# A whole two-layer network on one core: the modulation of both layers moved into the layer-0 program, and its zero stores to ScalarE's queue

## The chip, the core and the metric

The kernel runs on one core of a Trainium2 chip: TensorE, VectorE (DVE in the rows), ScalarE (ACT), GpSimd (POOL), SyncE (SP, which here only issues DMAs), and 16 DMA engines that move data between DRAM and on-chip memory. The metric is device microseconds from start to end of one execution.

## The reference

x has 4,096 tokens of D = 256 numbers, all float32. Each layer first turns a small vector c into six rows of 256, and these modulate everything in the layer:

```
mod = (silu(c) @ wmod).reshape(1, 6, 1, 256)
sa, ca, ga, sb, cb, gb = (mod[:, i] for i in range(6))
ga = (2 * (ga >= 0) - 1) * maximum(abs(ga), 0.25)      # gb likewise
h = layernorm(x) * (1 + ca) + sa
x = x + ga * attention(h)
h = layernorm(x) * (1 + cb) + sb
x = x + gb * mixture_of_experts(h)
```

Layer 0's attention is linear with a decay over blocks of 128 tokens (K and Q are sigmoids), and its mixture has 8 experts of which each token takes the best two by a softmax. Layer 1 has other attention and another mixture; its code is not touched by the change.

## The kernel before

The program is a row of stages, each a block with one instruction stream per engine and a barrier at its end: `setup`, `fronts`, `experts_pass`, and then layer 1. The prediction names the first two.

`setup` is the modulation of both layers. SyncE loads c, all of wmod for both layers (3 MB, one DMA), Wv transposed, Wo of layer 0, and Wo and bias of layer 1. ScalarE waits for all six loads and takes silu. TensorE multiplies: rows (the products with 512 columns, silu spread over 128 partitions), columns (the same numbers turned, one per partition, products with one column), and Wv·Wo. Each float32 product is two records in the profile. VectorE makes the gates `ga`, `gb` from the rows, writes `modc` (shift and scale as columns), `wv0` (Wv·Wo times the gate), and the layer-1 weights with their gate folded in.

`fronts` is layer 0 up to the routing of tokens to experts. It works on 8 chunks of 512 tokens in a software pipeline: step s handles chunk s (`a`: K, Q, V), s − 1 (`b`: attention), s − 2 (`c`: second layer norm and router), s − 3 (`r`: softmax and the best two) and s − 4 (`q`: positions). For chunk a, `normalise(0, a)` writes xh1, TensorE transposes it (L349), ScalarE and VectorE write one half each of hT with the modulation (L456, L586), TensorE makes K and Q (L380), ScalarE the four sigmoids (L469), TensorE V (L398). GpSimd computes the reciprocal roots (`rstd_of`, L308 and L310), scales the experts' second weights `w2` by the gate (L327; SyncE loads them, stores them to `w2s` and loads the next two), and at `q` scatters the tokens of a chunk by eight indirect DMAs into the DRAM buffer `xs` (L322). `xs` has 34,816 rows, and all of it must be zero before the first scatter: VectorE sets a tile `zeros` of 128x4352, and SyncE stores it 16 times (L289), 2,176 KB each. These stores stand on SyncE's queue behind the loads of x, and the stores of w2s stand behind them:

```
for i in range(ZDMAS):
    sp.dma_start(rows[i], zeros[:]).then_inc(zero_stored, 16)
for e in range(E0):
    sp.wait_ge(w2_scaled, e + 1)
    sp.dma_start(d["w2s"][:, e], w2[:, e % 2]).then_inc(w2_stored, 16)
    if e + 2 < E0:
        sp.wait_ge(w2_stored, 16 * e + 16)
        sp.dma_start(w2[:, e % 2], d["w2"][:, e + 2]).then_inc(w2_loaded[e % 2], 16)
```

Ahead of its first step VectorE takes the statistics of chunks 0 and 1 of x, so it waits for both; TensorE and ScalarE wait for all small constants (`loaded`). A chunk of x comes from DRAM in rows of 1 KB. The order on each engine is the order of the code, and semaphores set the rest. At its end VectorE makes the table of experts by some 18 small operations (to L650).

Of the kernel before, what the change touches and what calls it, by code (L numbers as in the profile page):

```python
# [18 lines left out]
ALU = mybir.AluOpType  # L19
# [75 lines left out]
def setup(nc, d, s):  # L95

    with ExitStack() as ctx:
        sb = lambda n, sh, dt=F32: ctx.enter_context(nc.sbuf_tensor(n, sh, dt))
        sem = lambda n: ctx.enter_context(nc.semaphore(n))
        psum = [ctx.enter_context(nc.psum_tensor(f"set_ps{i}", [P, 512], F32)) for i in range(8)]  # L100
        wmod = sb("wmod", [P, 2, KH, 6 * D])
        cvec = sb("cvec", [P, 2, KH])
        silu_c = sb("silu_c", [P, 2, KH])
        silu_rep = sb("silu_rep", [P, 2, KH, P])
        wvT = sb("wvT", [P, KH, D])
        wo0 = sb("wo0", [P, KH, D])
        raw = sb("gate_raw", [P, 4, D])
        sign = sb("gate_sign", [P, 4, D])
        size = sb("gate_size", [P, 4, D])
        loaded, silu_done, rep_done, mod_done, cols_done = (sem(x) for x in  # L110
            ("mod_loaded", "silu_done", "rep_done", "mod_done", "cols_done"))
        raw_done, sign_done, gates_done, wv_done, fold_done = (sem(x) for x in
            ("raw_done", "sign_done", "gates_done", "wv_done", "fold_done"))
        with nc.Block() as block:
            @block.sync
            def _(sp):
# [4 lines left out]
            @block.scalar  # L121
            def _(act):
                act.wait_ge(loaded, 96)
                nc.scalar.activation(silu_c[:], cvec[:], ACT.Silu).then_inc(silu_done, 1)

            @block.tensor
            def _(pe):
                pe.wait_ge(rep_done, 1)
                for layer in range(2):
                    for n in range(3):  # L130
                        for k in range(KH):
                            last = nc.tensor.matmul(psum[3 * layer + n][:], silu_rep[:, layer, k, :],
                                                    wmod[:, layer, k, n * 512:(n + 1) * 512],
                                                    start=k == 0, stop=k == KH - 1)
                last.then_inc(mod_done, 1)
                for layer in range(2):
                    for i, m in enumerate((0, 1, 3, 4)):
                        for h in range(KH):
                            col = (layer * 4 + i) * KH + h
                            for k in range(KH):  # L140
                                last = nc.tensor.matmul(
                                    psum[6][:, col:col + 1],
                                    wmod[:, layer, k, m * D + h * P:m * D + (h + 1) * P],
                                    silu_c[:, layer, k:k + 1], start=k == 0, stop=k == KH - 1)
                last.then_inc(mod_done, 1)
                for h in range(KH):
                    for k in range(KH):
                        last = nc.tensor.matmul(psum[7][:, h * D:(h + 1) * D], wvT[:, k, h * P:(h + 1) * P],
                                                wo0[:, k, :], start=k == 0, stop=k == KH - 1)
                last.then_inc(wv_done, 1)  # L150

            @block.vector
            def _(v):
                v.wait_ge(silu_done, 1)
                nc.vector.tensor_copy(silu_rep[:].rearrange("p a b c -> p (a b) c"),
                                      merged(silu_c[:]).unsqueeze(2).to_broadcast([P, 2 * KH, P])).then_inc(rep_done, 1)
                v.wait_ge(mod_done, 1)

                nc.vector.tensor_copy(raw[:, 0, :], psum[1][:, 0:D])
                nc.vector.tensor_copy(raw[:, 1, :], psum[2][:, D:2 * D])  # L160
                nc.vector.tensor_copy(raw[:, 2, :], psum[4][:, 0:D])
                nc.vector.tensor_copy(raw[:, 3, :], psum[5][:, D:2 * D])
                nc.vector.tensor_copy(s["sb1"][:], psum[4][:, D:2 * D])
                nc.vector.tensor_scalar(s["cb1"][:], psum[5][:, 0:D], 1.0, None, ALU.add).then_inc(raw_done, 1)
                v.wait_ge(raw_done, 1)

                nc.vector.tensor_scalar(sign[:], raw[:], 0.0, 2.0, ALU.is_ge, ALU.mult)
                nc.vector.tensor_scalar(size[:], raw[:], -1.0, None, ALU.mult).then_inc(sign_done, 1)
                v.wait_ge(sign_done, 1)
                nc.vector.tensor_tensor(size[:], size[:], raw[:], ALU.max).then_inc(sign_done, 1)  # L170
                v.wait_ge(sign_done, 2)
                nc.vector.tensor_scalar(size[:], size[:], 0.25, None, ALU.max).then_inc(sign_done, 1)
                v.wait_ge(sign_done, 3)
                nc.vector.scalar_tensor_tensor(s["gates"][:].rearrange("p a b -> p (a b)"), merged(sign[:]), -1.0,
                                               merged(size[:]), ALU.add, ALU.mult).then_inc(gates_done, 1)
                v.wait_ge(mod_done, 2)
                nc.vector.tensor_copy(s["modc"][:], psum[6][:, 0:16]).then_inc(cols_done, 1)
                v.wait_ge(cols_done, 1)
                for i in (1, 3, 5, 7):
                    nc.vector.tensor_scalar(s["modc"][:, KH * i:KH * i + KH], s["modc"][:, KH * i:KH * i + KH], 1.0, None, ALU.add)  # L180
                v.wait_ge(gates_done, 1)
                v.wait_ge(wv_done, 1)
                for h in range(KH):
                    nc.vector.scalar_tensor_tensor(s["wv0"][:, h, :], psum[7][:, h * D:(h + 1) * D], 1.0 - DECAY,
                                                   s["gates"][:, 0, :], ALU.mult, ALU.mult)
                for k in range(KH):
                    nc.vector.tensor_tensor(s["wo1"][:, k, :], s["wo1"][:, k, :], s["gates"][:, 2, :], ALU.mult)
                nc.vector.tensor_tensor(s["bo1"][:], s["bo1"][:], s["gates"][:, 2, :], ALU.mult)
                nc.vector.tensor_copy(s["gb1"][:], s["gates"][:, 3, :]).then_inc(fold_done, 1)
                v.wait_ge(fold_done, 1)  # L190

def sem_maker(nc, prefix, handles):
    def sem(name):
        handles.append(nc.alloc_semaphore(prefix + name))
# [2116 lines left out]
```

## Time and profile before

| | |
|---|---|
| time, median of 3 | 2,633.72 us (2,627.93 to 2,634.74) |
| profiled execution | 2,628.4 us, its span 2,626.7 us |
| TensorE busy | 2,439.3 us (93%) |
| ScalarE, VectorE, GpSimd busy | 1,498.7, 904.8, 411.2 us |
| DMA | 233.78 MB, mean 89 GB/s |
| first DMA of `fronts` | 42.17 us |
| first DMA of `experts_pass` | 317.65 us |

The span is from the first to the last instruction; windows are given in us from its start. A row of the timeline merges instructions of the same kind that follow each other. "SPq" rows are DMA issues: their length is how long SyncE was held by the issue, not how long the data took; that is the time to landing.

### The profile page before, as it was taken

To read this page: it belongs to the slowest core of one execution; us is meant where nothing else is said; L and a number is where in the kernel's file an instruction comes from. 1 tells how busy PE (TensorE), PEld (TensorE's weight loads), DVE (VectorE), ACT (ScalarE), POOL (GpSimd) and SP (SyncE) were. 2 spreads that over 40 slices of the span, in tenths; PEclk is the share of its full clock that TensorE was granted. 3 is DMA by queue.
4 is the path that set the end of the run, shared out by engine and by line. 5 is a ranking of instruction groups with operands and counts; after the bars stand their busy time and mean duration, and the time that the engine had idled before them with its cause. 6 is when DMAs were issued, how large, how long until landed. Compare 5 with 4: busy or idle time off the path is not lost.

```text
span 2626.7 us, 36340 instructions
## 1 busy us (share of the span) xinstructions
PE 2439.3 (93%) x13932; PEld 1475.4 (56%) x13932; DVE 904.8 (34%) x2010; ACT 1498.7 (57%) x2160; POOL 411.2 (16%) x442
## 2 busy tenths in 40 slices
PE   5989399996978879999999999999999999999999
PEld 3768288884546653222222222222226888888888
DVE  3656322223748783201311130112123333334332
ACT  0323022221536668999999999999995322322331
POOL 1144500004614431000100010010010000000000
PEclk8999599997989989999999999999999999999999
DMA  5952376662202343211321131011003000000000
GB/s 181 430 204 83 119 252 234 233 234 85 78 23 88 108 144 91 68 33 41 99 59 43 50 94 42 19 34 58 15 5 149 25 25 0 25 25 25 25 9 8
DMA packets 109760, 233.78 MB, mean 89 GB/s; under 512 B 17268, under 2 KB 55412, under 8 KB 106756
## 3 DMA queue, kind: packets, MB, share of 16 engines
q1 hardware_dynamic: 103444, 214.68, 24.4%
q0 software_dynamic: 6144, 16.79, 2.1%
q8 instruction: 111, 1.82, 0.3%
q14 instruction: 61, 0.50, 0.1%
HBM read 133.89 MB, written 97.58 MB: 88 GB/s over the span
## 4 chain that ended last, share of the span: by engine, by line
PE 35%; ACT 24%; issue 7%; DVE 4%; POOL 1%; DVEq 0%; ACTq 0%; POOLq 0%
ACT pq_prob L1851 23%; PE pq_ps L1723 6%; PE pq_ps L1706 5%; PE pq_ps L1707 5%; PE pq_ps L1708 5%; PE pq_ps L1621 4%; PE pq_ps L1603 3%; PE pq_ps L1479 1%; POOL pq_prob L1455 1%; PE pq_ps L1525 1%; PE pq_ps L1681 1%; PE pq_ps L1732 1%; DVE pq_headsq L1979 0%; PE pq_ps L1548 0%; DVE pq_xh L1965 0%
## 5 line engine op out<-in xcount | busy, mean ns | idle before, releaser
L1851 ACT ACTIVATE pq_prob<-pq_ps 128x1024 f32<-128x1024 f32 (+3 forms) x1152 | 986.9, 1126 | 31.3 <-PE pq_ps L1603 25.3
L1621 PE MATMUL pq_ps<-pq_prob,s_vx 128*17 128x512 f32 (+3 forms) x4608 | 568.9, 566 | 11.3 <-POOL pq_prob L1455 9.2
L1603 PEld LDWEIGHTS pq_ps<-pq_qst,pq_kst 50*128 50x128 f32 x2304 | 207.7, 184 | 568.2 <-ACT pq_prob L1851 523.9
L1603 PE MATMUL pq_ps<-pq_qst,pq_kst 50*128 50x512 f32 (+3 forms) x2304 | 491.7, 466 | 17.1 <-ACT pq_prob L1851 13.2
L1455 POOL TENSOR_SCALAR_AFFINE_SELECT pq_prob<-pq_prob 128x512 f32<-128x512 f32 x128 | 86.0, 672 | 889.4 <-ACT pq_prob L1851 889.4
L2017 DVE RECIPROCAL pq_out_n<-pq_den 128x512 f32<-128x512 f32 x32 | 107.3, 3352 | 279.2 <-DMA pq_den<-den 279.2
L2011 DVE COPY pq_o_sb<-pq_ps 128x512 f32<-128x512 f32 x32 | 21.9, 686 | 494.7 <-PE pq_ps L1621 494.4
L1621 PEld LDWEIGHTS pq_ps<-pq_prob,s_vx 128*17 128x17 f32 x4608 | 76.5, 95 | 158.8 <-issue 127.3
L763 ACT ACTIVATE ex_hid<-ex_u,ex_w 128x256 f32<-128x256 f32 x78 | 32.7, 470 | 216.6 <-PE ex_u L724 216.6
L1883 ACT ACTIVATE f_ha<-pq_ps 128x512 f32<-128x512 f32 x96 | 57.4, 598 | 158.3 <-PE pq_ps L1708 158.1
L724 PE MATMUL ex_u<-ex_xT,ex_w 128*128 128x256 f32 x624 | 142.1, 381 | 0.0
L737 PE MATMUL ex_d<-ex_w,ex_hid 128*128 128x256 f32 x624 | 140.9, 379 | 0.0
L2176 DVE SCALAR_TENSOR_TENSOR s_xres<-pq_ps,pq_f_we,s_xres 128x192 f32<-128x192 f32 x128 | 47.3, 412 | 259.4 <-PE pq_ps L1723 259.4
L737 PEld LDWEIGHTS ex_d<-ex_w,ex_hid 128*128 128x128 f32 x624 | 118.6, 190 | 16.1
L724 PEld LDWEIGHTS ex_u<-ex_xT,ex_w 128*128 128x128 f32 x624 | 116.4, 192 | 14.4
L875 POOL DMA_INDIRECT lk_yg<-xs,s_pos x64 | 61.9, 966 | 329.6 <-POOLq L203 311.2
L774 DVE TENSOR_SCALAR ex_hid<-ex_u,ex_w 128x256 f32<-128x256 f32 x78 | 34.1, 479 | 159.6 <-PE ex_u L724 159.6
L1723 PE MATMUL pq_ps<-f_downs,f_hb 128*128 128x192 f32 x512 | 85.8, 326 | 0.0
L1723 PEld LDWEIGHTS pq_ps<-f_downs,f_hb 128*128 128x128 f32 x512 | 83.5, 190 | 0.7
L1883 ACT ACTIVATE f_hc<-pq_ps 128x512 f32<-128x512 f32 x48 | 28.7, 598 | 86.1 <-PE pq_ps L1708 86.0
L1707 PE MATMUL pq_ps<-f_pA,f_wrest 128*128 128x512 f32 x192 | 74.8, 390 | 0.0
L1706 PE MATMUL pq_ps<-f_pA,f_wrest 128*128 128x512 f32 x192 | 74.8, 389 | 0.0
(331 smaller groups left out, 3598.3 us busy)
## 6 DMA issues: line engine op xcount, KB each, us to landing
xs<-l_zeros SPq DMA_DIRECT2D x16, 2176.0 KB, 49.3
ex_w<-w2s SPq DMA_DIRECT2D x39, 640.0 KB, 5.8
ex_w<-in_w SPq DMA_DIRECT2D x39, 514.0 KB, 3.8
ex_xt<-xs SPq DMA_DIRECT2D x39, 256.0 KB, 2.7
xs<-ex_y SPq DMA_DIRECT2D x39, 256.0 KB, 2.5
kT<-pq_turned SPq DMA_DIRECT2D x8, 1024.0 KB, 4.3
qT<-pq_turned SPq DMA_DIRECT2D x8, 1024.0 KB, 4.1
pq_kst<-kT SPq DMA_DIRECT2D x64, 128.0 KB, 2.9
```

The costliest lines, as they stand in the source:

```text
L724: last = nc.tensor.matmul(ps_u[2 * (n % 2) + j // 2][:, j % 2, :], w1[:, n % WR, k * H0 + j * P:k * H0 + (j + 1) * P], xT[:, n % 2, k, :], ...
L737: last = nc.tensor.matmul(ps_d[n % 2][:, t, :], hid[:, n % 2, k, t * P:(t + 1) * P], w2[:, n % WR, k * D:(k + 1) * D], start=k == 0, stop= ...
L1455: nc.gpsimd.affine_select(out=blk, in_=blk, compare_op=ALU.is_ge, fill=0.0, base=0, pattern=[[0, GH], [1, P]], channel_multiplier=-1).then ...
L1603: last = nc.tensor.matmul(ps[:, 2 * pair_of[m] + a, q0:], kst[g % 2][64 * a:64 * a + 50, pair, kc * CH + j * P:kc * CH + (j + 1) * P], qst ...
L1621: last = nc.tensor.matmul(ps[32 * h:32 * h + VW, 6 + u % 2, q0:], vx[:, kc, j, (g * GH + h) * VW:(g * GH + h + 1) * VW], prob[:, n % RING, ...
L1706: nc.tensor.matmul(up_ps[u % 4], weight(name, 0, k, j), parts[src][:, 0, k, :], start=k == 0, stop=False)
L1707: nc.tensor.matmul(up_ps[u % 4], weight(name, 1, k, j), parts[src][:, 0, k, :], start=False, stop=False)
L1708: last = nc.tensor.matmul(up_ps[u % 4], weight(name, 0, k, j), parts[src][:, 1, k, :], start=False, stop=k == kt - 1)
L1723: last = nc.tensor.matmul(down_ps[p][:, t % 2, :], plain[src][:, k, t * P:(t + 1) * P], downs[:, e, k, :], start=k == 0, stop=k == HT - 1)
L1851: nc.scalar.activation(prob[:, n % RING, 2 * pair:2 * pair + 2, q0:], ps[:, 2 * pair_of[m]:2 * pair_of[m] + 2, q0:], ACT.Exp).then_inc(exp ...
L1883: nc.scalar.activation(plain[dst][:, j, :], up_ps[u % 4], ACT.Silu if fn == "silu" else ACT.Gelu).then_inc(act_read, 1)
L2017: nc.vector.reciprocal(out_n[:], den[:]).then_inc(rec_ready, 1)
```

## The change

`setup` is gone, with its block. Layer 0's part of the modulation stands in `fronts` ahead of the first step, in pieces: SyncE loads wmod by column blocks in the order of use and mixes them with x (first the attention's shift and scale, then chunk 0 of x, then the gates, Wv and Wo, the constants, chunk 1 of x, the router's shift and scale). The columns of the router's shift and scale (`columns((3, 4))`) are made in step 0 between the sigmoids and V. Layer 1's part comes behind the last step: TensorE makes rows and columns, VectorE gates and folds, while GpSimd still scatters. The 16 zero stores are issued by ScalarE ahead of its first step; GpSimd sets the tile. TensorE's Wv·Wo and VectorE's folds are those of `setup`. GpSimd scales w2 after `rstd_of`, and VectorE makes the positions ahead of the second normalisation. There is one scatter semaphore for each of four buffers.

```diff
-def setup(nc, d, s):
...
-                for dst, src in ((cvec, d["cvec"]), (wmod, d["wmod"]), (wvT, d["wvT"]), (wo0, d["wo0"]),
-                                 (s["wo1"], d["wo1"]), (s["bo1"], d["bo1"])):
-                    sp.dma_start(dst[:], src).then_inc(loaded, 16)
...
             @block.sync
+                sp.dma_start(cvec[:], d["cvec"]).then_inc(c_loaded, 16)
+                sp.dma_start(wmod[:, :, 0:2 * D], d["wmod"][:, 0, :, 0:2 * D]).then_inc(ab_loaded, 16)
                 sp.dma_start(X[:, 0], x_dram[:, 0]).then_inc(x_loaded[0], 16)
+                sp.dma_start(s["ident"][:], d["ident"]).then_inc(loaded, 16)
+                for m in (2, 5):
+                    sp.dma_start(wmod[:, :, m * D:(m + 1) * D], d["wmod"][:, 0, :, m * D:(m + 1) * D]).then_inc(gate_loaded, 16)
+                sp.dma_start(wvT[:], d["wvT"]).then_inc(v_loaded, 16)
+                sp.dma_start(wo0[:], d["wo0"]).then_inc(v_loaded, 16)
                 for dst, src in small:
                     sp.dma_start(dst[:], src).then_inc(loaded, 16)
-                for c in range(1, NC):
+                sp.dma_start(X[:, 1], x_dram[:, 1]).then_inc(x_loaded[1], 16)
+                sp.dma_start(wmod[:, :, 3 * D:5 * D], d["wmod"][:, 0, :, 3 * D:5 * D]).then_inc(de_loaded, 16)
+                for c in range(2, NC):
                     sp.dma_start(X[:, c], x_dram[:, c]).then_inc(x_loaded[c], 16)
                 for e in range(2):
                     sp.dma_start(w2[:, e], d["w2"][:, e]).then_inc(w2_loaded[e], 16)
-                sp.wait_ge(zero_set, 1)
-                rows = d["xs"].rearrange("(i p r) n -> i p (r n)", p=P, r=ZROWS)
-                for i in range(ZDMAS):
-                    sp.dma_start(rows[i], zeros[:]).then_inc(zero_stored, 16)
+                sp.dma_start(s["wo1"][:], d["wo1"]).then_inc(fold_loaded, 16)
+                sp.dma_start(s["bo1"][:], d["bo1"]).then_inc(fold_loaded, 16)
+                sp.wait_ge(cols_done, 2)
+                sp.wait_ge(rows_done, 1)
+                sp.dma_start(wmod[:], d["wmod"][:, 1]).then_inc(one_loaded, 16)
...
             @block.gpsimd
+                g.memset(zeros[:], 0.0).then_inc(zero_set, 1)
...
-                    e = step - 1
-                    if 0 <= e < E0:
-                        g.wait_ge(w2_loaded[e % 2], 16 * (e // 2 + 1))
...
                     if live(a + 2):
                         rstd_of(0, a + 2)
                     if live(b):
                         rstd_of(1, b)
+                    e = step - 1
+                    if 0 <= e < E0:
+                        g.wait_ge(gates_ready, 1)
+                        g.wait_ge(w2_loaded[e % 2], 16 * (e // 2 + 1))
...
             @block.tensor
+                columns((0, 1), bank[6][:, 0:4])
+                rows_of(2, 1, bank[3][:, 0:D])
+                rows_of(5, 1, bank[3][:, D:2 * D]).then_inc(rows_done, 1)
...
                     if live(a):
                         pe.wait_ge(hT_act, a + 1)
                         pe.wait_ge(hT_dve, a + 1)
...
+                    if a == 0:
+                        pe.wait_ge(cols_kept, 1)
+                        pe.wait_ge(sig_done, 4)
+                        pe.wait_ge(wv_ready, 1)
+                        pe.wait_ge(de_loaded, 16)
+                        columns((3, 4), bank[4][:, 0:4])
                     if live(a):
                         pe.wait_ge(sig_done, 4 * a + 2)
...
+                layer = 1
+                pe.wait_ge(one_loaded, 16)
+                pe.wait_ge(rep_done, 2)
+                pe.wait_ge(x1_ready, 2 * NC)
+                pe.wait_ge(state_ready, TILES * NC)
+                rows_of(2, 1, bank[3][:, 0:D])
+                rows_of(5, 1, bank[3][:, D:2 * D]).then_inc(rows_done, 1)
+                rows_of(3, 2, bank[4][:]).then_inc(one_rows, 1)
+                columns((0, 1), bank[2][:, 0:4])

             @block.scalar
-                act.wait_ge(loaded, 16 * len(small))
+                act.wait_ge(c_loaded, 16)
+                nc.scalar.activation(silu_c[:], cvec[:], ACT.Silu).then_inc(silu_done, 1)
+                act.wait_ge(zero_set, 1)
+                rows = d["xs"].rearrange("(i p r) n -> i p (r n)", p=P, r=ZROWS)
+                for i in range(ZDMAS):
+                    act.dma_start(rows[i], zeros[:]).then_inc(zero_stored, 16)
+                act.wait_ge(loaded, 16 * len(small) + 16)
+                act.wait_ge(cols_ready, 1)
...
             @block.vector
-                v.memset(zeros[:], 0.0).then_inc(zero_set, 1)
+                spread_silu(0)
+                keep_columns(1, 0, bank[6][:, 0:4])
                 v.wait_ge(x_loaded[0], 16)
                 stats_of(0, 0)
                 normalise(0, 0)
+                keep_gates(0)
+                v.wait_ge(wv_done, 1)
...
+                spread_silu(1)
                 v.wait_ge(x_loaded[1], 16)
                 stats_of(0, 1)
...
                     if live(q):
                         carry_over(q)
+                        positions(q)
                     if live(c):
                         normalise(1, c)
...
+                    if a == 0:
+                        keep_columns(2, 4, bank[4][:, 0:4])
...
                 done(nc.vector.tensor_copy(s["table"][:], tab[:]))
+                keep_gates(1)
+                v.wait_ge(one_rows, 1)
...
+                keep_columns(3, 8, bank[2][:, 0:4])
...
```

The new functions that it calls:

```
def columns(ms, to):
    for i, m in enumerate(ms):
        for h in range(KH):
            for k in range(KH):
                last = nc.tensor.matmul(to[:, i * KH + h:i * KH + h + 1], wmod[:, k, m * D + h * P:m * D + (h + 1) * P],
                                        silu_c[:, layer, k:k + 1], start=k == 0, stop=k == KH - 1)
    last.then_inc(cols_done, 1)

def rows_of(m, n, to):
    for k in range(KH):
        last = nc.tensor.matmul(to, silu_rep[:, k, :], wmod[:, k, m * D:(m + n) * D], start=k == 0, stop=k == KH - 1)
    return last
```

`keep_gates(layer)` copies the two gate rows out of the matmul bank and makes the gates by five VectorE operations of 512 columns, as `setup` did at 1,024; `keep_columns` copies four columns and adds 1 to two of them; `spread_silu` repeats silu over 128 columns.

## Rows read from the trace of the kernel before

**Rows 1.** The page, part 2: busy tenths of the DMA engines in 40 slices

```profile
DMA  5952376662202343211321131011003000000000
```

**Rows 2.** Windows: length, busy us of the engines, TensorE clock, DMA share, GB/s

```profile
0.00:42.17 42.17, 24.85 (x96) 16.53 (x96) 9.45 (x23) 1.49 (x2) 0.19 (x4) 0.92 0.25 96
42.17:160.00 117.83, 99.10 (x452) 72.11 (x452) 61.30 (x171) 34.51 (x50) 20.61 (x23) 0.92 0.95 381
317.65:2626.70 2309.05, 2199.28 (x12780) 1290.78 (x12780) 738.80 (x1407) 1429.09 (x2058) 304.14 (x332) 0.98 0.23 74
```

**Rows 3.** Timeline of the modulation stage: start us, us, engine, line, what

```profile
14.76 12.68 PE L132 MATMUL set_ps<-wmod,silu_rep 128*128 128x512 f32 x24 [14.76 <-DVE silu_rep L155]
...
27.28 8.71 PE L141 MATMUL set_ps<-silu_c,wmod 128*128 128x1 f32 x64
...
35.85 3.76 PE L148 MATMUL set_ps<-wo,wvT 128*128 128x256 f32 x8
```

**Rows 4.** Timeline around the start of the layer-0 program

```profile
42.17 0.39 SPq L279 DMA_DIRECT2D s_xres<-in_x  x1
42.33 0.53 POOL L303 MEMSET l_state<- 128x512 f32 x1
...
43.15 3.69 DVE L572 MEMSET l_zeros<- 128x4352 f32 x1 [1.47 <-PEq L114]
...
52.88 0.78 ACT L456 ACTIVATE l_hT<-l_ps,s_modc 128x512 f32<-128x512 f32 x1 [38.63 <-PE l_ps L349]
...
54.62 9.78 PE L380 MATMUL l_ps<-l_hT,l_wkq 128*128 128x512 f32 x16 [0.99 <-DVE l_hT L586]
54.70 20.27 SPq L289 DMA_DIRECT2D xs<-l_zeros  x11
...
75.01 23.42 SPq L289 DMA_DIRECT2D xs<-l_zeros  x5
```

**Rows 5.** Source line 289, the zero stores: issue to landing

```profile
DMA to landing us min/median/max: 14.9/49.3/54.5
```

**Rows 6.** DMA in 0:6, in 44:52 and in 100:140 us

```profile
DMA packets 200, 1.38 MB, mean 230 GB/s; under 512 B 144, under 2 KB 144, under 8 KB 144
...
DMA packets 2761, 2.40 MB, mean 300 GB/s; under 512 B 692, under 2 KB 2633, under 8 KB 2761
...
DMA packets 1112, 17.19 MB, mean 430 GB/s; under 512 B 124, under 2 KB 124, under 8 KB 124
```

**Rows 7.** Waits of 130:340 us, and the starts of hT on VectorE

```profile
POOL l_w L327 <- DMA l_w<-in_w: 33.8, 1, 33.8
...
DVE l_xh L503 <- POOL l_rstd L310: 13.8, 1, 13.8
...
144.80 0.81 DVE L586 TENSOR_SCALAR l_hT<-l_ps,s_modc 128x512 f32<-128x512 f32 x1
...
180.30 0.81 DVE L586 TENSOR_SCALAR l_hT<-l_ps,s_modc 128x512 f32<-128x512 f32 x1
...
205.85 0.81 DVE L586 TENSOR_SCALAR l_hT<-l_ps,s_modc 128x512 f32<-128x512 f32 x1
```

**Rows 8.** Timeline of step 0: last sigmoid and the V products

```profile
64.24 3.62 PE L398 MATMUL l_ps<-s_wv,l_hT 128*128 128x256 f32 x16
...
64.44 0.69 ACT L469 ACTIVATE l_kqT<-l_ps,l_bkq 128x512 f32<-128x512 f32 x1 [1.03 <-PE l_ps L380]
```

**Rows 9.** Timeline of the end of the layer-0 program

```profile
288.50 1.06 PE L440 MATMUL l_ps<-l_mask,l_before 128*128 128x32 f32 x4 [4.42 <-DVE l_mask L537]
...
296.62 0.19 DVE L650 CAST s_table<-l_tab 1x78 uint32<-1x78 f32 x1
...
307.04 0.96 POOL L322 DMA_INDIRECT xs<-l_xh,s_pos  x1 [0.30 <-issue]
```

**Rows 10.** DMA in 621.9:622.2 us: queue, packets, MB, share of 16 engines

```profile
q1 hardware_dynamic: 77, 0.08, 71.6%
q0 software_dynamic: 13, 0.05, 43.1%
```

More of the change, by code:

```diff
@@ L91, in merged @@
     return ap.rearrange("p a b -> p (a b)")
-def setup(nc, d, s):
[L97 to L116, printed above, removed]
-                for dst, src in ((cvec, d["cvec"]), (wmod, d["wmod"]), (wvT, d["wvT"]), (wo0, d["wo0"]),
-                                 (s["wo1"], d["wo1"]), (s["bo1"], d["bo1"])):
-                    sp.dma_start(dst[:], src).then_inc(loaded, 16)
[L121 to L190, printed above, removed]
@@ L224, in fronts @@
         halfneg = sb("halfneg", [P, TILES])
-        zeros = sb("zeros", [P, ZROWS * D])
+        wmod = sb("wmod", [P, KH, 6 * D])
+        cvec = sb("cvec", [P, 2, KH])
+        silu_c = sb("silu_c", [P, 2, KH])
+        silu_rep = sb("silu_rep", [P, KH, P])
+        wvT = sb("wvT", [P, KH, D])
+        wo0 = sb("wo0", [P, KH, D])
+        gate_raw, gate_sign, gate_size = (sb(n, [P, 2 * D]) for n in ("gate_raw", "gate_sign", "gate_size"))
         w2 = sb("w2", [P, 2, W2ROW])
@@ L267, in fronts @@
              "pos_ready", "zero_stored", "w2_scaled", "w2_stored", "tab_seq"))
+        (c_loaded, ab_loaded, gate_loaded, de_loaded, v_loaded, fold_loaded, one_loaded, silu_done, rep_done, cols_done, cols_kept, cols_ready,
+         rows_done, raw_ready, signed, sized, gates_ready, wv_done, wv_ready, one_rows, one_kept, one_ready) = (sem(x) for x in
+            ("c_loaded", "ab_loaded", "gate_loaded", "de_loaded", "v_loaded", "fold_loaded", "one_loaded", "silu_done", "rep_done", "cols_done", "cols_kept",
+             "cols_ready", "rows_done", "raw_ready", "signed", "sized", "gates_ready", "wv_done", "wv_ready", "one_rows", "one_kept", "one_ready"))
         x_loaded = [sem(f"x_loaded{c}") for c in range(NC)]
[L269 removed]
+        w2_loaded = [sem(f"w2_loaded{i}") for i in range(2)]
+        scattered = [sem(f"scattered{i}") for i in range(XR)]
         X = s["xres"]
[L271 removed]
+        small = ((wkq, d["wkq"]), (bkq, d["bkq"]), (maskT, d["maskT"]), (dcol, d["dcol"]),
                  (wg, d["wg0"]), (iota, d["iota"]), (before, d["before"]), (bio, d["bio"]), (iow, d["iow"]))
@@ L567, in turn2 @@
                     v.wait_ge(trans2_done, 2 * c + 2)
+                    if c == 0:
+                        v.wait_ge(cols_ready, 2)
                     if c:
@@ L575, in _ @@
                 normalise(0, 0)
+                keep_gates(0)
+                v.wait_ge(wv_done, 1)
+                v.wait_ge(gates_ready, 1)
+                for h in range(KH):
+                    last = nc.vector.scalar_tensor_tensor(s["wv0"][:, h, :], bank[4][:, h * D:(h + 1) * D], 1.0 - DECAY, s["gates"][:, 0, :],
+                                                          ALU.mult, ALU.mult)
+                last.then_inc(wv_ready, 1)
+                spread_silu(1)
                 v.wait_ge(x_loaded[1], 16)
                 stats_of(0, 1)
-                v.wait_ge(loaded, 16 * len(small))
+                v.wait_ge(loaded, 16 * len(small) + 16)
                 nc.vector.tensor_scalar(carry[:, 0, :], iota[:], float(STRIDE), None, ALU.mult).then_inc(carried, 1)
@@ L650, in _ @@
                 done(nc.vector.tensor_copy(s["table"][:], tab[:]))
+                keep_gates(1)
+                v.wait_ge(one_rows, 1)
+                nc.vector.tensor_copy(s["sb1"][:], bank[4][:, 0:D])
+                nc.vector.tensor_scalar(s["cb1"][:], bank[4][:, D:2 * D], 1.0, None, ALU.add).then_inc(one_kept, 1)
+                keep_columns(3, 8, bank[2][:, 0:4])
+                v.wait_ge(gates_ready, 2)
+                v.wait_ge(fold_loaded, 32)
+                for k in range(KH):
+                    nc.vector.tensor_tensor(s["wo1"][:, k, :], s["wo1"][:, k, :], s["gates"][:, 2, :], ALU.mult)
+                nc.vector.tensor_tensor(s["bo1"][:], s["bo1"][:], s["gates"][:, 2, :], ALU.mult)
+                nc.vector.tensor_copy(s["gb1"][:], s["gates"][:, 3, :]).then_inc(one_ready, 1)
+                v.wait_ge(one_ready, 1)
     release(nc, handles)
```

71 lines of the change are left out of this document (57 added, 14 removed).

## The prediction

> **What bounds the kernel now.** I read the page first, for where the DMA engines are busy [rows 1]: of 40 slices of 65.7 us only the second is full, and from the fourth on they are at a third or less for most of the time. The windows by stage put numbers to it [rows 2]: the modulation stage takes 42.2 us with TensorE busy 24.9; from there to 160 us the DMA engines are at 0.95, while TensorE is busy 99 of 118 us; the expert pass and all behind it begin at 317.65. From there the code is unchanged (2,309 us), so I forecast only the first 317.65 us.
>
> Next I read the timeline of the first 70 us [rows 3, 4]. The modulation stage is a serial chain: all loads, then twelve row products (14.76 to 27.4), the columns (to 36.0), Wv·Wo (to 39.6) and folds. Then the first X load is issued at 42.17, ScalarE's first hT runs at 52.88 and the K/Q products start at 54.62. At 54.70 SyncE starts to issue the zero stores, and this is the row that matters most: eleven issues hold the queue for 20.27 us and five more for 23.42. An issue is not free when the queue behind it is full.
>
> How full shows in the landings [rows 5]: the last store lands 54.5 us after its issue begins, about 50 us after that issue ends. At 430 GB/s [rows 6] that is 21.5 MB, 9.6 stores of 2.23 MB. So an engine is let go when about 6.4 of its 16 stores have passed.
>
> Last, I read step 4 [rows 7]. GpSimd waits 33.8 us for a w2 load that SyncE could issue only after the w2s store, queued behind the zeros, had landed. `rstd_of` stands behind it on GpSimd, so VectorE waits 13.8 us for rstd. VectorE's hT comes at 144.80, 180.30 and 205.85: that step lasted 35.50, the next 25.55.
>
> **The change, part by part.**
>
> *The stall in step 4 goes.* The w2s store now stands on SyncE's queue and the zeros on ScalarE's; rstd also comes before the scaling. Gain 35.50 − 25.55 = 9.95 us. All zeros are issued tens of us before step 4, so `zero_stored` is no new wait. Bounds: nothing (if the wait moves elsewhere) and 13.8.
>
> *Step 0 gets longer.* `columns((3, 4))` is 8 products, 16 records at 8.71/64 = 0.136 us [rows 3], 2.2 us, and they wait for the fourth sigmoid, which ends at 65.13 where the V products began at 64.24 [rows 8]: V starts 0.9 + 2.2 = 3.1 us later. Bounds 2 and 5 (half clock).
>
> *Layer 1's modulation at the end* lies beside GpSimd's scatters. TensorE is free at 289.6 [rows 9]; 8 records of 256 columns at 0.47 (3.76/8), 4 of 512 at 0.53 to 1.06 (12.68/24 and twice that) and 16 column records at 0.14 to 0.27 take 8 to 12 us, to 301.6 at most. VectorE's table ends at 296.8, and its whole modulation work for both layers was 9.45 us [rows 2], so half of it, 4.7 us, ends by 306.3 even if all of it stands behind TensorE. The last scatter's issue ends at 308.0, and it has yet to land. Cost 0; without that cover it would be up to 9.5 us. `positions` ahead of `normalise` gives the scatters about 2 us in step 8, but VectorE's statistics of chunk 7 (272.9) still release the next rstd: 0, bounds −3 and +2. The 1.5 MB load of layer 1's weights, 3.6 us of DMA at 430 GB/s, comes behind step 0 and has 190 us to land.
>
> *The prologue: when can step 0 start?* The 42.17 us before the first X load go. Three things decide in their place.
>
> (a) Modulation itself. After its loads it is some 12 us of work (gate rows 3.8, VectorE 4.7 at most, Wv·Wo 3.8), beside the rest. It does not decide.
>
> (b) ScalarE. GpSimd's memset has no row at this size: VectorE took 3.69 us, and GpSimd 0.53 for 512 of the 4,352 columns, 4.5 for all [rows 4]. With 0.8 for the start the first zero store is issued at about 5 us, moves at about 6, and ScalarE is let go when 6.4 stores (14.2 MB, 33 us at 430 GB/s) have passed: 39 us alone, later by whatever loads pass in between. Its first hT waits for that.
>
> (c) The loads. VectorE waits for chunk 1 of x before step 0, and ScalarE and TensorE wait for the small constants. By 6 us about 1.4 MB have passed (1.38 MB in the first 6 us here) [rows 6]: modulation columns, chunk 0, ident, one gate block. Everything else competes with the zeros on the same 16 engines. Sizes matter here. In 100 to 140 us 17.19 MB went in 1,112 packets, 124 of them small: the 988 others have 17.4 KB each, one row of zeros, and there is one small record to eight of them. At 430/16 = 26.9 GB/s an engine needs 0.648 us for one. Loads are packets of one DRAM row: 2,761 for 2.40 MB while x was loading. Counted per engine (rows/16), what is left up to chunk 1 is 16 (gate) + 8 + 8 (wvT, wo0) + 58 (constants) + 32 (chunk 1) = 122 packets and 14 end records.
>
> If the engines alternate between the two queues packet by packet, 136 turns of the loads need 136 turns of the zeros, which are 121 zero packets: 121 × 0.648 = 78.4 us, plus 5.3 for the loads' 125 KB per engine at about 24 GB/s, plus some 3 for the small records. Chunk 1 lands near 6 + 87 = 93 us. Its statistics, the carry and hT take 3.1, so the K/Q products start at 96 where they started at 54.6: +41.5. ScalarE, let go at about 46, is not what decides.
>
> Does the trace show such turns? The nearest row is a stretch in which GpSimd's queue and SyncE's both have work [rows 10]: 13 packets with 0.05 MB against 77 with 0.08 MB in 0.3 us. Both move, in small packets, and few engines have both at once, so it excludes neither equal turns nor equal bytes. The packet sizes, 17.4 KB against 1 to 2 KB, are what makes me take turns by packet. The bounds of (c) are +41.5, and −2 to −16 if loads come early and only ScalarE decides.
>
> On this the Trainium skill, page "DMA: Bandwidth & Descriptors", section "Queues, rings and completion order", says that each DMA engine round-robins between the queues at packet granularity; by that rule the sum is the one I take. The trace neither confirms nor contradicts it for the queues of SyncE and ScalarE, as every hardware-queue store and load here is SyncE's.
>
> *Sum:* +41.5 + 3.1 − 9.95 + 0 = +34.7 us. The profiled execution took 2,628.4 (span 2,626.7 and 1.7 around it), 0.2% under the median of 2,633.72. I make it 2,663 us.
>
> **Rivals.** One result of the timing of this kernel can tell 0.3%, about 8 us.
>
> *Bytes are shared, or load packets are grouped.* The 7.0 MB of loads left at 6 us pass while ScalarE is still held: 14.2 + 7.0 MB, the loads at 350 GB/s, 6 + 33 + 20 = 59 us at most and about 50 if half of them pass. The first hT moves from 52.88 by −3 to +6. With +3.1 and −9.95 that gives −10 to −1: 2,618 to 2,628, about 2,624. For it: [rows 10] has bytes of the same order. Against: the unequal packets.
>
> *Turns by whole DMA.* Each of the 13 loads left waits for one zero store, 5.2 us, and chunk 1 comes at 6 + 13 × 5.2 = 74 us: K/Q at 77, +22, net +15, 2,644. No row speaks for it.
>
> *ScalarE is not held* (the other side). If its queue takes sixteen stores at 0.47 us each it is free at 12, and if loads get half the bytes chunk 1 is there at 16 and K/Q start at 19: −36 + 3.1 − 9.95 = −43, 2,586 us. It decides only if both hold; with ScalarE held to 39 us the gain is at most 21. Against it stand 43.7 us of issues on SyncE [rows 4]. The Trainium skill's section "Issuing engines are not separate DMA queues" on the same page calls issue time usually small beside the DMA; on that, row and rule differ here, and the row decides.
>
> *The end is uncovered:* layer 1's modulation ends after the scatters, +1 to +6. Small, and it adds to any case.
>
> **How the numbers follow.** Turns by packet 0.48, whole DMAs 0.09, shared bytes 0.33, ScalarE free or let go much earlier 0.10. The time is the likeliest case's, 2,663, with its own range 2,648 to 2,674. Faster by over 0.3% (under 2,620 against the profiled run): 0.10 and about a third of the shared case, 0.20. Slower (over 2,636): the first two and 0.02 of the shared one with an uncovered end, 0.59. Same: 0.21. The range takes in the shared case and leaves out the last: 2,613 to 2,674.
>
> **What would show it.** Right: the K/Q products of step 0 start near 96 us, chunk 1 lands within a few us of the last zero packet, and in that time SyncE's queue has about as many packets as ScalarE's; step 4 has no gap on TensorE; the DMA share is 1.0 up to 96 us and low after. Wrong: K/Q start at 50 to 60 right after ScalarE's last issue (bytes shared), or ScalarE issues sixteen stores in under 10 us. The forecast stands or falls with when chunk 1 of x lands.

## The result, and the profile after

The changed kernel takes 2,660.59 us (median of 4 runs, 2,659.75 to 2,662.75) where the kernel before took 2,630.98 (median of 4, 2,627.93 to 2,634.74): ratio 1.0113, interval 1.0095 to 1.0131. It is slower by 1.1%. Its profiled execution took 2,660.33 us, span 2,658.6, so the span to account for is 31.9 us over that of before.

The page first, parts 1, 2 and 3 (busy us and share, tenths of 40 slices of 66.5 us, queues with packets, MB and share):

```profile
PE 2436.0 (92%) x13912; PEld 1478.3 (56%) x13912; DVE 921.2 (35%) x2014; ACT 1498.9 (56%) x2160; POOL 415.3 (16%) x443
...
PEclk6799879998898989999999999999999999999999
DMA  9722256663311234310320131112003000000000
...
q1 hardware_dynamic: 102228, 179.03, 21.0%
q10 hardware_dynamic: 2304, 35.65, 3.1%
```

The full DMA slice is now the first instead of the second [rows 1], and a new queue q10 has 35.65 MB, the zeros; q1 is SyncE's. TensorE's busy time is 3 us less than before, so what was lost is waiting. The windows by stage, the first two being the time before and in step 0:

```profile
0.00:79.72 79.72, 12.95 (x40) 10.11 (x40) 11.35 (x34) 3.55 (x4) 5.93 (x10) 0.63 0.98 405
79.72:106.19 26.47, 16.79 (x58) 10.56 (x59) 5.61 (x18) 4.72 (x7) 2.50 (x4) 0.76 1.03 404
...
349.56:2658.60 2309.04, 2199.04 (x12780) 1292.18 (x12780) 739.21 (x1407) 1429.28 (x2058) 304.40 (x332) 0.98 0.23 74
```

From `experts_pass` on it is 2,309.04 us, as before [rows 2]. All of the loss lies ahead, and the first 79.7 us are DMA at 0.98 with TensorE busy for 13. The timeline shows who waits (start us, us, engine, line, what, idle time before it and its releaser):

```profile
4.55 41.52 ACTq L424 DMA_DIRECT2D xs<-l_zeros  x16
58.95 0.78 ACT L436 ACTIVATE l_hT<-l_ps,s_modc 128x512 f32<-128x512 f32 x1 [56.27 <-PE l_ps L302]
...
57.71 1.97 PE L302 MATMUL l_ps<-s_ident,l_xh 128*128 128x128 f32 x8 [34.37 <-DMA l_iow<-in_iow]
...
13.23 19.21 SPq L205 DMA_DIRECT2D l_wmod<-in_wmod  x1
32.49 67.50 SPq L207 DMA_DIRECT2D s_xres<-in_x  x6
...
77.78 1.40 DVE L467 BATCH_NORM_STATS2 l_stats<-s_xres 128x6 f32<-128x256 f32 x4 [53.45 <-DMA s_xres<-in_x]
...
79.72 0.81 DVE L606 TENSOR_SCALAR l_hT<-l_ps,s_modc 128x512 f32<-128x512 f32 x1
...
99.89 1.40 DVE L467 BATCH_NORM_STATS2 l_stats<-s_xres 128x6 f32<-128x256 f32 x4 [17.44 <-DMA s_xres<-in_x]
...
106.19 0.81 DVE L606 TENSOR_SCALAR l_hT<-l_ps,s_modc 128x512 f32<-128x512 f32 x1 [2.77 <-PE l_ps L302]
...
80.63 9.33 PE L338 MATMUL l_ps<-l_hT,l_wkq 128*128 128x512 f32 x16 [20.95 <-issue]
90.78 1.92 PE L269 MATMUL l_ps<-l_silu_c,l_wmod 128*128 128x1 f32 x16 [0.82 <-issue]
```

The reader is to see three things. ScalarE is held by its own issues until 46.07, but its hT waits on until 58.95, because TensorE's transposes (L302) wait for the last of the constants until 57.71. VectorE waits 53.45 us for chunk 1 of x, and that decides: K/Q start at 80.63, where they started at 54.62 [rows 4]. Then it waits once more, 17.44 us for chunk 2, in the middle of step 0.

The queues tell why. DMA of after in 6:8, 8:10, 10:77.78 and 98:100 us (queue, packets, MB, share of 16 engines):

```profile
q1 hardware_dynamic: 509, 0.46, 86.9%
...
q10 hardware_dynamic: 28, 0.49, 56.7%
q1 hardware_dynamic: 310, 0.41, 56.4%
...
q10 hardware_dynamic: 1761, 27.31, 94.0%
q1 hardware_dynamic: 1765, 1.69, 7.1%
...
q1 hardware_dynamic: 729, 0.72, 102.3%
q10 hardware_dynamic: 8, 0.02, 2.2%
```

From 10 us until chunk 1 has landed the two queues pass 1,761 and 1,765 packets: equal turns, with 27.31 MB for one and 1.69 MB for the other. Once the zeros end, near 98 us, the loads pass 729 packets in 2 us. The Trainium skill says that an engine takes its queues in turn, a packet at a time, and that a packet is several descriptors ("DMA: Bandwidth & Descriptors", section "Queues, rings and completion order"). The trace agrees on the turns, also in a short window (52 and 53 packets in 40:42 us). They are counted here in the profile's packets, one DRAM row each, and no run tells a turn of one row from a turn of a few.

By the starts of hT on VectorE (before, after) the 31.9 us lie here:

| stretch | before | after | difference |
|---|---|---|---|
| up to the start of step 0 | 53.67 | 79.72 | +26.05 |
| step 0 | 16.87 | 26.47 | +9.60 |
| step 1 | 24.25 | 25.68 | +1.43 |
| step 4 | 35.50 | 25.54 | −9.96 |
| step 7's hT to the first DMA of `experts_pass` | 86.25 | 91.04 | +4.79 |

Their sum is 31.91; the other steps differ by 0.01 at most. The last stretch had a surprise. VectorE's write of the positions takes 0.17 us elsewhere, but in after twice 2.5 us, each time beside a scaling of w2 by GpSimd:

```profile
285.52 2.49 DVE L539 CAST s_pos<-l_posf 128x8 uint32<-128x8 f32 x1
...
306.02 2.48 DVE L539 CAST s_pos<-l_posf 128x8 uint32<-128x8 f32 x1
...
285.06 2.92 POOL L258 TENSOR_TENSOR l_w<-l_w,s_gates 128x1280 f32<-128x1280 f32 x1
305.56 2.91 POOL L258 TENSOR_TENSOR l_w<-l_w,s_gates 128x1280 f32<-128x1280 f32 x1
...
290.18 5.25 PE L348 MATMUL l_ps<-l_vk,l_ktok 128*128 128x256 f32 x16 [4.31 <-issue]
...
322.74 6.02 PE L275 MATMUL l_ps<-l_wmod,l_silu_rep 128*128 128x256 f32 x12
328.59 1.84 PE L269 MATMUL l_ps<-l_silu_c,l_wmod 128*128 128x1 f32 x16
...
338.79 0.96 POOL L248 DMA_INDIRECT xs<-l_xh,s_pos  x1 [0.30 <-issue]
```

The CAST begins after the scaling and ends with it (288.01 and 287.98, 308.50 and 308.47). Layer 1's modulation itself ends well under cover: TensorE at 330.4, VectorE's copy of gb at 335.7, GpSimd's last scatter at 339.8.

### The profile page after: what moved, and what is told of

Same layout as the page of the kernel before. It is cut to its first block, busy times and chain, and to the rows that moved or that the text cites. A ratio compares the mean times of both kernels' runs of the same rounds, so it can differ in the third digit from the quotient of the medians.

```text
span 2658.6 us, 36325 instructions
## 1 busy us (share of the span) xinstructions
PE 2436.0 (92%) x13912; PEld 1478.3 (56%) x13912; DVE 921.2 (35%) x2014; ACT 1498.9 (56%) x2160; POOL 415.3 (16%) x443
## 3 DMA queue, kind: packets, MB, share of 16 engines
q10 hardware_dynamic: 2304, 35.65, 3.1%
## 4 chain that ended last, share of the span: by engine, by line
PE 34%; ACT 24%; issue 8%; DVE 4%; POOL 1%; DVEq 0%; ACTq 0%; POOLq 0%
ACT pq_prob L1884 23%; PE pq_ps L1756 6%; PE pq_ps L1739 5%; PE pq_ps L1740 5%; PE pq_ps L1741 5%; PE pq_ps L1654 4%; PE pq_ps L1636 3%; PE pq_ps L1512 1%; POOL pq_prob L1488 1%; PE pq_ps L1558 1%; PE pq_ps L1714 1%; PE pq_ps L1765 1%; DVE pq_headsq L2012 0%; PE pq_ps L1581 0%; DVE pq_xh L1998 0%
## 5 line engine op out<-in xcount | busy, mean ns | idle before, releaser
L338 PE MATMUL l_ps<-l_hT,l_wkq 128*128 128x512 f32 x128 | 58.6, 612 | 20.9 <-issue 20.9
L1740 PE MATMUL pq_ps<-f_pA,f_wrest 128*128 128x512 f32 x192 | 74.9, 390 | 0.0
```

Source lines behind the costliest of these rows:

```text
L1740: nc.tensor.matmul(up_ps[u % 4], weight(name, 1, k, j), parts[src][:, 0, k, :], start=False, stop=False)
```

## The experiments

Three questions: is it the turns, and would anything else in the change have cost this much; how much of the loss is ScalarE being held; and what lengthened step 0 and the end. Each kernel is the changed one with the edit shown, unless it says otherwise. Each time is the median of four runs (seven for e3, five for e8).

**The zeros back on SyncE, behind the loads of x and w2** (e1).

```diff
             @block.sync
...
                     sp.dma_start(w2[:, e], d["w2"][:, e]).then_inc(w2_loaded[e], 16)
+                sp.wait_ge(zero_set, 1)
+                for i in range(ZDMAS):
+                    sp.dma_start(rows[i], zeros[:]).then_inc(zero_stored, 16)
...
             @block.scalar
...
-                act.wait_ge(zero_set, 1)
-                for i in range(ZDMAS):
-                    act.dma_start(rows[i], zeros[:]).then_inc(zero_stored, 16)
```

> The changed kernel with the 16 zero stores back on SyncE's queue, behind the loads of x and w2; all else as changed. Theory (loads and zeros take turns packet by packet when they are on two queues, and this is what holds step 0 back): with one queue the loads pass first, chunk 1 of x is there by 18 us instead of 77.8, ScalarE is never held, the K/Q products of step 0 start near 20 us (80.6 now) and step 0 no longer waits for chunk 2 (17.4 us). Span about 2,590 to 2,600, 60 to 68 us under the changed kernel. A stall of up to 5 us can come back in steps 3 and 4, as the w2s store stands behind the zeros again. Rival (the moved modulation itself, its chain of waits, or the amount of DMA work holds step 0, whoever issues the zeros): K/Q start at 60 or later and the span stays within 20 us of 2,658.6.

Measured 2,594.74 us (2,594.58 to 2,597.40), 0.9866 of before (0.9849 to 0.9882). K/Q of step 0 start at 21.70, hT on VectorE at 20.79, and step 0 takes 19.25 us.

```profile
19.79 42.33 SPq L213 DMA_DIRECT2D xs<-l_zeros  x16
...
21.70 9.35 PE L342 MATMUL l_ps<-l_hT,l_wkq 128*128 128x512 f32 x16 [5.92 <-issue]
31.88 1.92 PE L273 MATMUL l_ps<-l_silu_c,l_wmod 128*128 128x1 f32 x16 [0.82 <-issue]
...
217.94 2.49 DVE L539 CAST s_pos<-l_posf 128x8 uint32<-128x8 f32 x1
```

One block of code, moved, changes the sign of the result: the queue of the zeros costs 2,660.59 − 2,594.74 = 66 us, and the rest of the change gains. Step 4 has no stall here either, although the w2s stores stand behind the zeros again, as in the kernel before:

```profile
80.94 4.47 SPq L221 DMA_DIRECT2D w2s<-l_w  x1
118.48 0.33 SPq L224 DMA_DIRECT2D l_w<-in_w  x1
...
123.28 2.90 POOL L262 TENSOR_TENSOR l_w<-l_w,s_gates 128x1280 f32<-128x1280 f32 x1 [7.99 <-DMA l_w<-in_w]
```

GpSimd waits 8.0 us for the late w2, but it has made the reciprocal roots first, so nobody waits for it. Step 0 is 2.4 us over before, the columns' price without any wait. The long CAST is there too, and the end stretch takes 92.38.

**Zeros in packets of 1 KB** (e2). The same bytes to the same places, each store cut into rows of one token.

```diff
-                rows = d["xs"].rearrange("(i p r) n -> i p (r n)", p=P, r=ZROWS)
+                rows = d["xs"].rearrange("(i r p) n -> i p r n", p=P, r=ZROWS)
-                    act.dma_start(rows[i], zeros[:]).then_inc(zero_stored, 16)
+                    act.dma_start(rows[i], zeros[:].rearrange("p (r n) -> p r n", r=ZROWS)).then_inc(zero_stored, 16)
```

> The changed kernel, ScalarE still issues all zeros ahead of its first step, but each zero store goes to DRAM rows of 1 KB (17 packets of 1 KB where there was one of 17.4 KB); same bytes, same queues. Theory of turns by packet: a turn of the zeros now lasts some 0.05 us instead of 0.65, so the loads get about half of the packets and bytes: chunk 1 lands near 20 to 25 us, gates before 15. Then only ScalarE's issues hold step 0: it is let go when all but what the queue can hold has passed, at 50 to 75 us (the queue may hold fewer bytes of small packets). Span 2,625 to 2,655 by where that falls. Rival (bytes or whole transfers are what the queues share): the size of the zero packets changes nothing, chunk 1 lands at 75 to 80 us as now and the span stays within 5 us of 2,658.6.

Measured 2,683.79 us (2,682.66 to 2,684.05), ratio 1.0200 (1.0183 to 1.0217). DMA in 20:40 us, and then ScalarE's timeline:

```profile
q1 hardware_dynamic: 3477, 4.28, 58.2%
q10 hardware_dynamic: 3480, 3.54, 49.8%
```

```profile
4.55 104.25 ACTq L424 DMA_DIRECT2D xs<-l_zeros  x16
108.94 0.78 ACT L436 ACTIVATE l_hT<-l_ps,s_modc 128x512 f32<-128x512 f32 x1 [106.26 <-issue]
```

The turns stay equal, 3,477 to 3,480, and with small zero packets they now share the bytes too. Chunk 1 lands at 19.6 us instead of 77.8. That settles the landing: packets, not bytes or whole DMAs. But the kernel got slower, because ScalarE is held until 108.8. I had expected far less of that. When it is let go, only 4.02 MB of the zeros have yet to pass, where after has 20.54 MB left at 46.07: in packets of 1 KB far fewer of the zeros' bytes wait in the queue, so almost all of them must pass first.

**Zeros once all of x has landed** (e3): ScalarE's hold alone, without the loads' loss.

```diff
                 act.wait_ge(zero_set, 1)
+                act.wait_ge(x_loaded[NC - 1], 16)
```

> The changed kernel with one more wait: ScalarE issues its zeros when the last chunk of x has landed. Theory (two costs of the change at the front: starved loads, and ScalarE held while its queue is full): the starving is gone, chunk 1 lands by 18 us, the last chunk by 22 us; ScalarE starts to issue at 22 and is held for 33 to 42 us more, so its first hT runs at 55 to 64 and the K/Q products start at 57 to 66; step 0 has no wait for chunk 2. Span 2,658.6 less 15 to 24 for the start and 7 for step 0: 2,628 to 2,637. Rival (an issue doesn't hold ScalarE for so long when the loads are gone): K/Q start below 35 us and the span is under 2,610.

Measured 2,637.98 us (2,636.25 to 2,640.49), ratio 1.0029 (1.0017 to 1.0040).

```profile
25.43 37.15 ACTq L425 DMA_DIRECT2D xs<-l_zeros  x16
62.71 0.78 ACT L437 ACTIVATE l_hT<-l_ps,s_modc 128x512 f32<-128x512 f32 x1 [60.02 <-issue]
...
63.54 9.84 PE L338 MATMUL l_ps<-l_hT,l_wkq 128*128 128x512 f32 x16 [46.99 <-ACT l_hT L437]
```

All loads were early (VectorE's hT at 21.11), and still K/Q start at 63.54, right behind ScalarE's last issue, where e1 has 21.70. Sixteen stores on a compute engine's queue cost 43 us (2,637.98 − 2,594.74) with no load starved, some 2 of them by TensorE's clock (the V products take 5.25 us here, 3.70 in e1). So mending the starved loads alone gives back only 23 of the 66 us. The other case, loads starved but ScalarE free, was not run. In after ScalarE was let go 11.6 us before the constants came and 34.6 us before K/Q could start, so there its hold cost nothing by itself.

**The zeros of the kernel before on ScalarE** (e5; before, with only that moved, ahead of ScalarE's wait for the constants).

```diff
             @block.sync
...
-                sp.wait_ge(zero_set, 1)
-                for i in range(ZDMAS):
-                    sp.dma_start(rows[i], zeros[:]).then_inc(zero_stored, 16)
...
             @block.scalar
+                act.wait_ge(zero_set, 1)
+                for i in range(ZDMAS):
+                    act.dma_start(rows[i], zeros[:]).then_inc(zero_stored, 16)
```

> The kernel before with one part of the change alone: the 16 zero stores are issued by ScalarE ahead of its first step; modulation stays a stage of its own. Theory (the queue holds the engine that issues it, and loads on the other queue get one packet for each zero packet): ScalarE issues from 47 us and is held for some 41, so its first hT runs near 88 instead of 52.9 (+35); the later chunks of x come every 22 us and are in time for steps of 25; the first w2 loads stand behind them and land only when the zeros end near 140, and GpSimd waits for them in step 1 ahead of rstd, 10 to 15 us more; the stall of step 4 goes (-10). Span 2,650 to 2,670. Rival (only the early start of the layer-0 program made the zeros harmful, since loads of both stages meet there): the first hT stays below 60 us and the span comes out at or under 2,627.

Measured 2,676.69 us (2,675.31 to 2,679.31), ratio 1.0177 (1.0160 to 1.0194), a few us over what I expected. SyncE's and ScalarE's timeline:

```profile
49.96 84.15 SPq L283 DMA_DIRECT2D s_xres<-in_x  x7
134.15 6.21 SPq L285 DMA_DIRECT2D l_w<-in_w  x2
...
49.71 39.47 ACTq L445 DMA_DIRECT2D xs<-l_zeros  x16
89.28 0.78 ACT L456 ACTIVATE l_hT<-l_ps,s_modc 128x512 f32<-128x512 f32 x1 [75.38 <-issue]
```

Among the waits of GpSimd (in total, times, longest us):

```profile
POOL l_w L323 <- DMA l_w<-in_w: 46.8, 1, 46.8
```

K/Q of step 0 start at 90.11, behind ScalarE's last issue, and hT of step 1 comes at 106.10 instead of 70.54, +35.6 (2.8 of it because in this execution the first load of x was issued at 45.01 and not at 42.17 [rows 4]). The stall of step 4 is not removed but comes earlier and doubled: SyncE is held by the loads of x until 134 and only then issues the first w2, so step 2 takes 44.83 us instead of 24.82, +20.0, and step 4 gets its 9.96 back. That is +45.6 at the hT of step 7. My expectation had this wait in step 1 and at 10 to 15 us. The slowdown needs nothing of the moved modulation.

**x in packets of 4 KB** (e8). A chunk is read as 128 rows of 4 KB instead of 512 of 1 KB, so tokens stand in another order inside a chunk; the work is the same, but the result is that of a permuted input and not the reference's.

```diff
-                x_dram = d["x"].rearrange("(c t p) n -> p c t n", t=TILES, p=P)
+                x_dram = d["x"].rearrange("(c p t) n -> p c t n", t=TILES, p=P)
```

> The changed kernel, but a chunk of x is read from DRAM as 128 rows of 4 KB instead of 512 of 1 KB: same bytes, same queues, a quarter of the packets (the tokens of a chunk then stand in another order in the tiles, so the attention over time is that of a permuted input; the amount of work is the same). Theory (the loads' wait is counted in packets): chunk 1 needs 24 turns of about 0.67 us less and lands near 62 instead of 77.8, K/Q start near 64.5, chunk 2 comes near 80 and step 0 waits for it at most a few us: VectorE's second hT at 85 to 88 instead of 106.2, span 2,637 to 2,642. Rival (the loads' share is by bytes): the landing of chunk 1 and the span don't move by more than 2 us.

Measured 2,641.26 us (2,637.56 to 2,643.44), ratio 1.0039 (1.0023 to 1.0054), 19 us less than after. Chunk 1 needs 8 turns of an engine instead of 32 and lands at 60.5 instead of 77.8; in 10:60.5 the queues pass 1,298 and 1,299 packets. Turns can be bought back by larger packets on the loads' side.

**GpSimd scales w2 ahead of the reciprocal roots** (e4), as the order was before.

```diff
-                    if live(a + 2):
-                        rstd_of(0, a + 2)
-                    if live(b):
-                        rstd_of(1, b)
                     e = step - 1
                     if 0 <= e < E0:
                         g.wait_ge(gates_ready, 1)
...
+                    if live(a + 2):
+                        rstd_of(0, a + 2)
+                    if live(b):
+                        rstd_of(1, b)
```

> The changed kernel with GpSimd's scaling of w2 put back ahead of rstd_of, as before the change; all else as changed. In the changed kernel the stretch from the last hT of VectorE to the first load of the expert pass is 4.8 us longer (91.04 against 86.25), and in steps 8 and 9 the conversion of the positions on VectorE takes 2.49 us instead of 0.17 and ends when GpSimd's scaling ends. Theory (VectorE is held while GpSimd's two-operand operation runs, and the moved scaling now falls on it): the conversion is back at 0.17, the stretch shrinks by 3 to 5 us, span 2,654 to 2,656. Rival (the longer stretch comes from layer 1's modulation or from positions ahead of the normalisation): no change, within 1 us. The gain of 10 us at step 4 should stay, as the zeros and w2s are on two queues.

Measured 2,655.42 us (2,652.04 to 2,656.34), ratio 1.0091 (1.0074 to 1.0107). Its row for the one at 285.52:

```profile
284.89 0.17 DVE L539 CAST s_pos<-l_posf 128x8 uint32<-128x8 f32 x1
```

Both long CASTs are gone and the end stretch takes 84.84 us instead of 91.04, less than before's 86.25. The median moved by 5.2 us, the stretch by 6.2.

**The same, with the positions back behind the products** (e7).

```diff
                         carry_over(q)
-                        positions(q)
                     if live(c):
                         normalise(1, c)
...
+                    if live(q):
+                        positions(q)
```

> The fourth experiment (scaling of w2 ahead of rstd_of, span 2,653.0, last stretch 84.8 us against 86.25 before the change) with the positions also back behind the product with the mask, so that both orders are those of before the change. Theory: positions ahead of the normalisation were worth 1.4 us by themselves, and layer 1's modulation at the end costs nothing: last stretch 86.0 to 86.5, span 2,654 to 2,655. Rival (the 1.4 us are not of the order of the positions, or modulation at the end has a cost that was covered by them): 84.8 or less, or over 87.

Measured 2,658.15 us (2,653.65 to 2,660.64), ratio 1.0099 (1.0082 to 1.0116), higher than expected. The end stretch is 86.52: the old order costs 1.7 us of e4's gain, and the stretch is that of before. The rest is not from the edit. In this execution chunk 1 landed at 87.99 instead of 77.6 (e4), with equal turns again (2,028 and 2,032 packets in 10:87.99), and one gate block took 14.8 us to land where neither took over 6.6 in after. Chunk 2 landed at 99.93 as ever, so step 0 was short and step 1 began 6.7 us later than in e4. About 3.4 us of that are TensorE's clock: in 100:110 us the granted clock is 0.66, and the V products take 6.58 us where e1 has 3.70.

```profile
103.35 6.58 PE L362 MATMUL l_ps<-s_wv,l_hT 128*128 128x256 f32 x16
```

Why one load is 10 us later from one execution to the next is open; it was not tried.

**The version that the runs point to** (e6): zeros on SyncE as in e1; GpSimd scales ahead of the roots from step 5 on (as in e4) and behind them in the steps before, where w2 may be late.

```diff
+                    e = step - 1
+                    if 0 <= e < E0 and step >= 5:
+                        g.wait_ge(gates_ready, 1)
...
                     if live(a + 2):
                         rstd_of(0, a + 2)
                     if live(b):
                         rstd_of(1, b)
                     e = step - 1
-                    if 0 <= e < E0:
+                    if 0 <= e < E0 and step < 5:
                         g.wait_ge(gates_ready, 1)
```

> The zeros on SyncE's queue behind the loads, as in the first experiment (span 2,592.9 there), and the scaling of w2 ahead of rstd_of from step 5 on, as in the fourth (which was 5.6 us faster than the changed kernel); in steps 1 to 4 it stays behind rstd_of. Theory: the two gains add, since one lies before step 1 and the other behind step 7: span 2,585 to 2,588, the stretch from the last hT on VectorE to the expert pass 85 to 86 us instead of 92.4. Rival (GpSimd's wait for the late w2 loads, which this kernel still has in steps 3 and 4, moves into the steps and takes it back): span 2,592 or more.

Measured 2,590.34 us (2,588.24 to 2,592.95), ratio 0.9848 (0.9832 to 0.9865): 1.5% under the kernel before and 2.6% under the changed one. Its end stretch is 85.28 (e1: 92.38); step 0 was 2.1 us longer than in e1, where no edit touches it. That is TensorE's clock again: the granted clock in 35:40 us is 0.79 where e1 has 1.00, and the V products take 5.21 us instead of 3.70. Why the clock fell in this execution and not in that of e1 is open.

## Why the prediction was right or wrong

The time (2,663 forecast, 2,660.6 measured) and its mechanism, turns by packet, came out. That the time came within 3 us is in part luck. The start was 15.5 us too long and step 0 6.5 us too short (44.6 predicted for both together, 35.7 measured), and two terms that I had at nothing, step 1 (+1.4) and the end (+4.8), fill most of the rest. Of the signs that I had named for being right, the equal turns and the missing gap at step 4 came; K/Q near 96 and chunk 1 within a few us of the last zero packet did not (80.63, and some 20 us before it).

*Step 4's stall goes, −9.95.* Measured −9.96, with the same 25.5 us step as its neighbours. I had given two reasons, the zeros on the other queue and rstd ahead of the scaling, and in the changed kernel each is enough without the other. e1 has only the second: the zeros stand ahead of w2s on SyncE's queue as before, and step 4 takes 25.55. e4 has only the first, with the scaling ahead of rstd, and step 4 takes 25.55 as well. In the kernel before, moving the zeros alone only moves the stall to step 2 (e5), since the first w2 loads are late there.

*The loads' turns, +41.5.* Right in kind, mis-sized: K/Q moved by 26.0. The step that failed is "by 6 us about 1.4 MB have passed ... at 5 us issued, moves at about 6". The store was issued at 4.55, but its first packet shows only in 8:10. By 6 us 960 load packets (1.04 MB) had passed, 60 to an engine, where I took 80, but the loads then went on nearly alone: by 10 us it was 1,779, 111 to an engine. 110 turns remained instead of 136, at 67.8/110 = 0.62 us each, so chunk 1 landed at 10 + 67.8 = 77.8 and not at 93. My count of the turns to chunk 1 (80 + 136 = 216) was near the 221 of the trace.

*Step 0, +3.1.* Measured +9.60. The columns cost about what I said: 1.92 us in the row at 90.78, and e1's step 0, which waits for no load, is 2.4 us over before. What I left out is the next chunk: VectorE takes the statistics of chunk 2 ahead of its work of step 0, chunk 2 lands at 99.9 with the end of the zeros, and vk, which TensorE's next transposes wait for, stands behind it. I had costed one late load and not asked which is late next. Two loads bound step 1: its hT comes 6.3 us after chunk 2 lands (106.19 − 99.89 here, 84.41 − 78.11 in e8), or 21 to 25 us after chunk 1, by the clock (40.04 − 18.86 in e1, 112.61 − 87.99 in e7), whichever is later. So in after chunk 1 could have landed 3.8 to 7.2 us later at no cost. In e7 it came 10.2 us later and hT 6.4 us later, and some 3.4 of these are the lower clock.

*Step 1* was 1.43 us longer, which the forecast lacks. TensorE had stood idle for 7.95 us behind VectorE's wait, and from 104.2 to 107.6 us the granted clock is 0.50, the lower of its two levels (1.2 GHz): the 16 records of L309 take 3.42 us where the step in before took 1.95.

*ScalarE let go at about 46, not deciding.* It was 46.07. e3 shows what it is worth if it does decide: K/Q at 63.5.

*Layer 1's modulation hidden, 0.* Right: 4 us of cover were left. *Positions ahead of the normalisation, 0 (−3 to +2)*: −1.7 (e7 against e4). *Scaling behind `rstd_of`*: I counted it only as a help for step 4. It cost +6.2 in the end stretch, since it now runs beside VectorE's CAST; that no row of before was costed for it is the miss, though one showed the effect:

```profile
96.23 3.96 DVE L503 TENSOR_SCALAR l_xh<-s_xres,l_mv,l_rstd 128x256 f32<-128x256 f32 x4 [0.63 <-POOL l_rstd L310]
...
96.16 2.90 POOL L327 TENSOR_TENSOR l_w<-l_w,s_gates 128x1280 f32<-128x1280 f32 x1
```

This is before: normalising four tiles takes 3.96 us beside the scaling, 1.38 in the steps in which the two don't meet.

*The rivals.* Shared bytes: refuted by 27.31 against 1.69 MB. Whole DMAs in turn: refuted by e2 and by the packets, though not by the landing alone, for its 74 us for chunk 1 is nearer to the measured 77.8 than my 93. ScalarE not held: refuted by 41.52 us of issues. With the zeros off ScalarE the kernel lands at 2,594.7 (e1), near that rival's 2,586, but by another way than it describes.

## What to carry to other kernels

Put bulk stores of large packets behind the loads that the start waits for, on the same queue; on a second queue they took every other turn here, and the loads in small packets waited by the count of packets and not of bytes. Do not issue a long run of stores from a compute engine that has work waiting: sixteen of them held ScalarE for 37 to 42 us here, and for 104 us in small packets. When one late load is costed, ask in the same sentence which load is late next, and whose work stands behind it.

## What the runs showed of the hardware that I had not expected

How much of the zeros is still to pass when ScalarE is let go is fixed neither in bytes nor in packets. With 17.4 KB packets it was let go at 46 us with 1,340 packets (20.54 MB) left, and in e3 with 1,339; with the same 35.65 MB in 1 KB packets it was let go at 109 us with 3,960 packets (4.02 MB) left.

A small VectorE operation from on-chip memory to on-chip memory can be held for the whole of a GpSimd operation of two operands: 2.49 us instead of 0.17, ending 0.03 us behind it, in after and e1 (in e2, e3 and e8 the longest of these CASTs takes 2.49 us too), and on another line in before. Where the two don't meet (e4, e6, e7) no CAST takes over 0.20 us. The Trainium skill says that VectorE, in a mode that takes two ports or with two on-chip inputs, and GpSimd share a pair of ports as an exclusive lock, and that the loser blocks for the whole instruction ("SBUF — State Buffer", section "SBUF: two separate sides"). The rows agree on the wait, which lasts to the end of GpSimd's operation; no run here measured the ports or VectorE's mode.
